# A quantizer's last pass, its token units and its squares are moved between VectorE, ScalarE and GpSimd

## What was changed

The quantizer's last pass (block values times their scale) goes from VectorE to GpSimd (rescale, behind the square of the next unit); scl has three buffers, and the scale is made by another VectorE instruction. All twelve remaining token units are prepared in attention, 80 units in place of 72, and GpSimd normalizes them; feed forward has none. In feed forward the squares are GpSimd's, and VectorE rounds unit k-1 before it scales unit k. The old semaphore qo is split into q (VectorE's last pass) and f (rescale); load waits on q, put on f.

```diff
-X_ATT = [0, 1, 3, 4]
-X_FFN = [5, 7, 8, 9, 11, 12, 13, 15]
+X_ATT = [0, 1, 3, 4, 5, 7, 8, 9, 11, 12, 13, 15]
...
             def load(k):
-                e.wait_ge(s_qo, k - 2)
+                e.wait_ge(s_q, k - 2)
                 e.dma_start(out=win[k % 3][:, 0:UNITS[k][3]], in_=unit_rows(k)).then_inc(d_win[k % 3], 16)
             def put(k):
                 kind, i, c0, cl = UNITS[k]
-                e.wait_ge(s_qo, k + 1)
+                e.wait_ge(s_f, k + 1)
...
                 if k == UNIT_OF[("d", 0, 0)]:
                     e.wait_ge(s_sco, event(VO_AT[3]) + 1)
+                    load_xqT(0)
                 put(k)
                 if k + 3 < KF:
                     load(k + 3)
-            load_xqT(0)
...
# GpSimd
+            def rescale(k):
+                F = UNITS[k][3]
+                NB = F // 16
+                dst, done, before = out_of(k)
+                e.wait_ge(s_q, k + 1)
+                if before:
+                    e.wait_ge(done, before)
+                e.tensor_tensor(out=dst[:, 0:F].rearrange("p (b w) -> p b w", w=16),
+                                in0=Mb[k % 2][:, 0:F].rearrange("p (b w) -> p b w", w=16),
+                                in1=scl[k % 3][:, 0:NB].unsqueeze(2).broadcast_to([128, NB, 16]),
+                                op=ALU.mult).then_inc(s_f, 1)
...
                 cl = UNITS[k][3]                       # square(k)
                 e.wait_ge(s_w, k + 1)
-                e.wait_ge(s_qo, k)
+                e.wait_ge(s_f, k - 1)
...
+            def load_normal(k):
+                t = UNITS[k][1]
+                e.wait_ge(d_win[k % 3], 16 * (loads_before(k) + 1))
+                e.tensor_scalar(out=win[k % 3][:, :], in0=win[k % 3][:, :], scalar1=rstd[:, t:t + 1],
+                                scalar2=nmr[:, t:t + 1], op0=ALU.mult, op1=ALU.add).then_inc(s_xn, 1)
...
                     square(k)                          # attention
+                    if k > KA:
+                        rescale(k - 1)
+                    if UNITS[k + 2][0] == "x":
+                        load_normal(k + 2)
+            rescale(KF - 1)
             divide(13)
...
             divide(15)
...
+            for k in range(KF, NU):                    # feed forward
+                _, t, c0, _ = UNITS[k]
+                square(k)
+                if k > KF:
+                    rescale(k - 1)
+                if c0 == 0 and t >= 2:
+                    store(t - 2)
...
# ScalarE, feed forward
-                if k > KF:
-                    square(k - 1)
-            square(NU - 1)
...
# VectorE, attention
                     if UNITS[k][0] == "x":
-                        load_normal(k)
+                        v.wait_ge(s_xn, k - KA + 1)
                     else:
                         v.wait_ge(d_win[k % 3], 16 * (loads_before(k) + 1))
-                    to_grid(k)
+                    block_max(k)
+                    inverted = block_inverse(k, block_scale(k))
                     if k > KA:
-                        from_grid(k - 1)
+                        round_off(k - 1, round_up(k - 1))
+                    to_unit(k, inverted)
```

More of the change, by code:

```diff
@@ L49 @@
     UNITS += [("h", _t, c0, cl) for c0, cl in HGR]
-    if _t < len(X_FFN):
-        UNITS.append(("x", X_FFN[_t], 0, D))
 NU = len(UNITS)
@@ L169, in build_program @@
     eps = at("eps", [128, 1], F32, R5)
+    sixth = at("sixth", [128, 1], F32, R5 + 1472)
     negB = at("negB", [128, 8], F32, R5 + 32)
@@ L173, in build_program @@
     bm = at("bm", [128, 64], F32, R5 + 320)
-    scl = [at(f"scl{i}", [128, 64], F32, R5 + 576 + 256 * i) for i in range(2)]
+    scl = [at(f"scl{i}", [128, 64], F32, (R5 + 576, R5 + 832, R2 + 16384)[i]) for i in range(3)]
     rcp = at("rcp", [128, 64], F32, R5 + 1088)
@@ L201, in build_program @@
     s_sco, s_exp, s_av, s_ev, s_rec, s_ctx = [sem(n) for n in ("sco", "exp", "av", "ev", "rec", "ctx")]
-    s_dv, s_w, s_mp, s_ma, s_qo = [sem(n) for n in ("dv", "w", "mp", "ma", "qo")]
+    s_dv, s_w, s_mp, s_ma, s_q, s_f, s_xn = [sem(n) for n in ("dv", "w", "mp", "ma", "q", "f", "xn")]
     s_gu, s_sil, s_h, s_dn, s_out = [sem(n) for n in ("gu", "sil", "h", "dn", "out")]
@@ L314, in _ @@
                 put(k)
-                if k + 3 < NU and UNITS[k + 3][0] == "x":
-                    load(k + 3)
                 if kind == "h" and c0 == HGR[2][0] and t + 2 < 16:
@@ L326, in _ @@
             e.memset(selk[:], 0.5).then_inc(s_prep, 1)
+            e.memset(sixth[:], 1.0 / (6.0 * GRID)).then_inc(s_prep, 1)
             e.memset(latN[:].rearrange("p (k m) -> p k m", m=128)[:, :, 0:64], 1.0).then_inc(s_prep, 1)
@@ L337, in _ @@
                                     scalar2=nmr[:, t:t + 1], op0=ALU.mult, op1=ALU.add).then_inc(s_apply, 1)
+                if p >= 1 and 2 * (p - 1) in X_NOW:
+                    rescale(X_NOW.index(2 * (p - 1)))
                 if p == 1:
@@ L386, in square @@
                 e.wait_ge(s_w, k + 1)
-                e.wait_ge(s_qo, k)
+                e.wait_ge(s_f, k - 1)
                 e.tensor_tensor(out=Mb[k % 2][:, 0:cl], in0=win[k % 3][:, 0:cl], in1=win[k % 3][:, 0:cl],
                                 op=ALU.mult).then_inc(s_mp, 1)
+            def load_normal(k):
[3 more added lines that the diff above has]
+                                scalar2=nmr[:, t:t + 1], op0=ALU.mult, op1=ALU.add).then_inc(s_xn, 1)
+            load_normal(KA)
+            load_normal(KA + 1)
             for it in range(16):
@@ L417, in _, with store @@
                 e.dma_start(out=xo[t][:, :], in_=x_tok[t * 128:(t + 1) * 128, :]).then_inc(d_xo[t], 16)
-            for t in range(16):
+            def store(t):
                 e.wait_ge(s_out, t + 1)
                 e.dma_start(out=o_out[t * 128:(t + 1) * 128, :], in_=xo[t % 2][:, :]).then_inc(d_st[t % 2], 16)
-                if t + 2 < 16:
-                    e.wait_ge(d_st[t % 2], 16 * (t // 2 + 1))
-                    e.dma_start(out=xo[t % 2][:, :], in_=x_tok[(t + 2) * 128:(t + 3) * 128, :]).then_inc(d_xo[t % 2], 16)
+            for k in (KF - 2, KF - 1):
+                e.wait_ge(out_of(k)[1], out_of(k)[2] + 16)
+            for k in range(KF, NU):
[5 more added lines that the diff above has]
+                    store(t - 2)
+                if c0 == HGR[1][0] and t >= 2:
+                    e.wait_ge(d_st[t % 2], 16 * (t // 2))
+                    e.dma_start(out=xo[t % 2][:, :], in_=x_tok[t * 128:(t + 1) * 128, :]).then_inc(d_xo[t % 2], 16)
+            rescale(NU - 1)
+            store(14)
+            store(15)
             e.wait_ge(d_st[0], 128)
@@ L489, in chunk @@
                     norm(n0, None)
-            e.wait_ge(s_prep, 4)
+            e.wait_ge(s_prep, 5)
             e.wait_ge(s_con, 3)
@@ L639, in square @@
                 if k >= 2:
-                    e.wait_ge(s_qo, k - 1)
+                    e.wait_ge(s_f, k - 1)
                 e.activation(out=Mb[k % 2][:, 0:cl], in_=win[k % 3][:, 0:cl], func=AF.Square).then_inc(s_ma, 1)
@@ L679, in _ @@
             for k in range(KF, NU):
[L680 to L687, removed]
-                if k > KF:
-                    square(k - 1)
-            square(NU - 1)
+                _, t, c0, _ = UNITS[k]
+                for ci in (c0 // 512, c0 // 512 + 1):
+                    cg, cl = 6 * t + ci, HCH[ci][1]
+                    e.wait_ge(s_gu, cg + 1)
+                    if cg >= 2:
+                        e.wait_ge(s_h, cg - 1)
+                    e.activation(out=gs[cg % 2][:, 0:cl], in_=psS[cg % 3][:, 0:cl], func=AF.Silu).then_inc(s_sil, 1)
         @blk.vector
@@ L695, in _, with blocks, block_max @@
             dv = Count()
-            def to_grid(k):
+            def blocks(k):
                 F = UNITS[k][3]
[L701 to L704, removed]
+                return win[k % 3][:, 0:F].rearrange("p (b w) -> p b w", w=16)
+            def block_max(k):
+                v.tensor_reduce(out=bm[:, 0:UNITS[k][3] // 16], in_=blocks(k), axis=AX.X, op=ALU.max,
@@ L705, in to_grid, with block_scale @@
                                 apply_absolute_value=True).then_inc(s_dv, 1)
                 v.wait_ge(s_dv, dv.up())
[L707 to L712, removed]
+            def block_scale(k):
+                NB = UNITS[k][3] // 16
+                if k >= 3:
+                    v.wait_ge(s_f, k - 2)
+                v.scalar_tensor_tensor(out=scl[k % 3][:, 0:NB], in0=bm[:, 0:NB], scalar=6e-12,
+                                       in1=sixth[:, 0:1].broadcast_to([128, NB]), op0=ALU.max,
+                                       op1=ALU.mult).then_inc(s_dv, 1)
+                return dv.up()
@@ L713, in to_grid, with block_inverse, to_unit @@
+            def block_inverse(k, ready):
+                NB = UNITS[k][3] // 16
+                v.wait_ge(s_dv, ready)
+                v.reciprocal(rcp[:, 0:NB], scl[k % 3][:, 0:NB]).then_inc(s_dv, 1)
+                return dv.up()
+            def to_unit(k, ready):
```

(47 more changed lines are left out.)

## The computation

```python
def fp4_quant_dequant(x):                       # blocks of 16 along the last dim
    xb = x.reshape(shape[:-1] + (shape[-1] // 16, 16))
    scale = jnp.maximum(jnp.max(jnp.abs(xb), axis=-1, keepdims=True) / 6.0, 1e-12)
    idx = jnp.searchsorted(_MID, jnp.abs(xb / scale))
    return (_GRID[idx] * jnp.sign(xb) * scale).reshape(shape)
...
xn = _layernorm(x)
# attention: q = xn Wq^T; latent = xn Wkv_down^T (64 wide); k, v from the latent; 8 heads; Wo
gate, y = fp4_linear(xn, w_gate), fp4_linear(xn, w_up)      # 1024 -> 2816
ffn = fp4_linear(silu(gate) * y, w_down)                    # 2816 -> 1024
x = x + attention(xn) + ffn
```

## Baseline

| what | before |
|---|---|
| median of 3 runs (lowest to highest) | 1351.51 us (1345.44 to 1427.09) |
| the profiled execution, and its span | 1345.94 us, 1344.4 us |
| busy: TensorE, VectorE, ScalarE, GpSimd | 76%, 79%, 52%, 21% of the span |
| GpSimd busy in the last 550 us | under 5% |
| evictions of the context sums (line 817), 15 of them | first at 268.1, last at 786.9 us: 37.06 us apart |
| VectorE's scale operation (line 707), mean | 0.61 us in 230 to 940 us, 0.20 us after 960 us |
| ScalarE's exponential (line 674) | 512 of 1.16 us, 517.7 us busy |

### Its profile

One profiled execution on the slowest core, in us unless ns is written; L12 is line 12 of the kernel. 1 busy time (PEld: TensorE's weight loads), 2 busy tenths in 40 slices (PEclk: granted clock), 3 DMA queues, 4 the chain that ended last, 5 costly groups with the idle time before them and its releaser, 6 DMA issues.

```text
span 1344.4 us, 18840 instructions; the slowest of 8 cores (1337.1 to 1344.4 us)
## 1 busy us (share of the span) xinstructions
PE 1018.9 (76%) x6074; PEld 433.0 (32%) x6074; DVE 1062.1 (79%) x1252; ACT 699.2 (52%) x776; POOL 283.4 (21%) x279
## 2 busy tenths in 40 slices
PE   1256667688686767687776747999999999999993
PEld 0133322222222222222222213444444444444441
DVE  4765328989989898989989858999999977777771
ACT  1244459889797979799797922222222212121120
POOL 2344222233333333333333330000000000000000
PEclk9777989999898989999898969999999999999997
DMA  7644283343333344544433422232332222232211
GB/s 226 225 166 143 69 154 102 94 109 97 95 103 103 103 103 103 111 105 104 99 92 94 97 66 73 57 85 84 85 84 85 85 64 61 71 81 77 69 53 45
DMA packets 171552, 131.81 MB, mean 98 GB/s; under 512 B 144704, under 2 KB 145856, under 8 KB 171456
## 3 DMA queue, kind: packets, MB, share of 16 engines
q1 hardware_dynamic: 159088, 104.97, 30.0%
q0 software_dynamic: 12368, 25.63, 7.0%
HBM read 88.76 MB, written 12.71 MB: 75 GB/s over the span
## 4 chain that ended last, share of the span: by engine, by line
PE 34%; DVE 32%; issue 19%; ACT 8%; DMA 2%; SPq 1%; POOL 1%; DVEq 1%; ACTq 0%; POOLq 0%
PE psC L538 7%; DVE win L725 7%; DVE win L727 7%; PE psC L587 6%; PE psS L567 6%; DVE bm L704 6%; PE psS L570 6%; ACT P L674 6%; DVE rcp L710 3%; PE psS L509 3%; DVE scl L707 3%; PE psS L453 3%; DVE win L841 2%; PE psC L580 1%; DMA xr<-x_tok 1%
## 5 line engine op out<-in xcount | busy, mean ns | idle before, releaser
L674 ACT ACTIVATE P<-psS,negB 128x1024 bf16<-128x1024 f32 x512 | 517.7, 1160 | 67.5 <-PE psS L511 67.3
L538 PE MATMUL psC<-P,latN 128*64 128x512 bf16 x2048 | 282.1, 395 | 148.1 <-ACT P L674 86.1
L687 ACT ACTIVATE gs<-psS 128x512 f32<-128x512 f32 x96 | 53.8, 561 | 332.7 <-PE psS L570 292.8
L388 POOL TENSOR_TENSOR Mb<-win 128x1024 bf16<-128x1024 f32 (+1 forms) x72 | 133.5, 1854 | 410.1 <-DVE wqo L732 379.6
L538 PEld LDWEIGHTS psC<-P,latN 128*64 128x64 bf16 x2048 | 115.5, 111 | 315.0 <-issue 277.1
L567 PE MATMUL psS<-WgT,xqT 128*128 128x512 bf16 (+1 forms) x768 | 172.3, 368 | 44.4 <-DVE win L841 27.4
L570 PE MATMUL psS<-WuT,xqT 128*128 128x512 bf16 (+1 forms) x768 | 171.5, 367 | 0.0
L725 DVE SCALAR_TENSOR_TENSOR win<-Mb,win 128x1024 f32<-128x1024 bf16 (+1 forms) x132 | 155.4, 1177 | 19.9 <-ACT Mb L641 19.5
L727 DVE SCALAR_TENSOR_TENSOR win<-Mb,win 128x1024 f32<-128x1024 bf16 (+1 forms) x132 | 155.3, 1177 | 14.8 <-DVE win L725 1.4
L712 DVE SCALAR_TENSOR_TENSOR win<-win,rcp 128x1024 f32<-128x1024 f32 (+1 forms) x132 | 155.6, 1179 | 13.8
L509 PE MATMUL psS<-qT,latT 64*128 64x512 bf16 x512 | 155.4, 383 | 10.0 <-ACT P L674 6.9
(11 more groups left out here) (77 smaller groups left out, 726.9 us busy)
## 6 DMA issues: line engine op xcount, KB each, us to landing
xr<-x_tok SPq DMA_DIRECT2D x16, 1024.0 KB, 6.8
win<-Wg SPq DMA_DIRECT2D x22, 512.0 KB, 3.7
win<-Wu SPq DMA_DIRECT2D x22, 512.0 KB, 4.0
Wq_f<-Wq SPq DMA_DIRECT2D x4, 2048.0 KB, 15.4
win<-Wd SPq DMA_DIRECT2D x16, 512.0 KB, 4.1
xo<-x_tok POOLq DMA_DIRECT2D x16, 512.0 KB, 3.5
o_out<-xo POOLq DMA_DIRECT2D x16, 512.0 KB, 3.1
win<-x_tok SPq DMA_DIRECT2D x12, 512.0 KB, 3.9
```

What stands on the lines that cost most here:

```text
L538: mm = e.matmul(psC[a * 64:(a + 1) * 64, n * 512:(n + 1) * 512], latN[:, w0:w0 + 64], P[(2 * g + a) % 4][:, c * 512:(c + 1) * 512], start= ...
L674: e.activation(out=P[(2 * g + a) % 4][:, :], in_=psS[ev % 3][:, :], func=AF.Exp, bias=negB[:, h:h + 1], scale=SCALE).then_inc(s_exp, 1)
```

## On the chip

The kernel now needs 2.6% more time.

| what | before | after |
|---|---|---|
| median of 10 runs (lowest to highest) | 1350.8 us (1345.44 to 1427.09) | 1385.78 us (1379.74 to 1470.81) |
| ratio to before | | 1.026, 95% interval 1.0236 to 1.0284 |
| the profiled execution, and its span | 1345.94, 1344.4 us | 1383.86, 1382.3 us |
| busy: VectorE, GpSimd | 1062.1, 283.4 us | 971.6, 635.8 us |
| last eviction of the context sums (psC into sraw) | 787.5 us | 858.7 us |

What follows compares the result with a forecast made beforehand. The prediction took a two-unit loop through GpSimd's rescale and the sync queue to bound attention: 50 us more there, 23 us less in feed forward, from 1346 us about 1373, said as 1376 us, 8 times in 10 between 1335 and 1412.

Steps and rivals of the forecast that it cites:

- The mechanism: In attention, units end on GpSimd's rescale, and the new loop through put and load, 7.85 us a unit, eats the gain.
- central step: Attention's sync queue issues the load of unit k+3 only behind the put of unit k, which waits for GpSimd's rescale.
- The size of the loop: Attention, scaling to scaling: square 1.9, rescale 2.0, put 1.3, landing 4.0, VectorE 6.1 plus 0.4; 15.7 us for two units.
- the scale operation's wait: In VectorE's unit work, the change ends this wait, 0.86 us to 0.20, helping a unit fall to about 6.1 us.
- The attention's sum: Attention: 62 x 7.85 + 8 narrower x 6.8 + 10 token units x 10.2 = 643 us against 593, 50 more.
- Feed forward's sum: Feed forward: 27 us won on eight tiles, some 8 by the earlier token load, about 12 lost; 23 us less.
- the two side terms: Feed forward: some 8 us won by earlier token load, about 12 lost while GpSimd finishes the last softmax inverses.
- the way to the other side: Attention: loads stay hidden, VectorE's 6.1 us sets the pace, kernel ends near 1270 us; faster by over 2% given 0.18.

## Review

### Why the prediction was right

The kernel was predicted slower, 1376 us, and took 1385.8, with a ratio of 1.026 to before (interval 1.0236 to 1.0284). The mechanism was as predicted. That the total came within 10 us is in part luck: attention grew by 21 us more than was put, and feed forward shrank by 10 us more.

**The main cause** is an order of issues on the sync queue. It issues the load of unit k+3 behind the put of unit k, and since the change the put waits for GpSimd's rescale, which stands behind the square of unit k+1. So the load became part of a loop over two units: square, rescale, put, load, VectorE's work. In attention VectorE waited 80 us for loads. With nothing changed but the load issued ahead of the put, the kernel took 1331.6 us in place of 1385.8, and these waits were gone. This was the prediction's central step, and it held. The swap takes away the wait for the rescale and the put's own issue of 1.2 us at once; the runs do not part the two.

**The size of the loop** was put at 7.85 us a unit and measured at 8.28. For two units that is 16.55 us where 15.7 was put. GpSimd's square and rescale (1.88 and 1.92 us) and the landing (4.0 us from the load's issue to VectorE's start) were near what was said. Two terms were too small, by about 0.5 us each in the chain read. The put and the hand-over to the load took 1.77 us (592.36 to 594.13), put at 1.3; in the unit behind it they took 1.40. And VectorE's own work, put at 6.1 us and 0.4 for hand-overs, took 7.0 from the block maximum of a landed unit (598.10) to the start of its square (605.14). The prediction took it, without a reason given, that the scale operation's wait would end, 0.86 us to 0.20; in the change another instruction makes the scale. The wait did not end: on average over 300 to 760 us it took 1.11 us in the changed kernel against 0.70 before, as this group of the changed kernel's instructions shows (busy us, mean ns, idle us before):

```profile
L773 DVE SCALAR_TENSOR_TENSOR win<-Mb,win 128x1024 f32<-128x1024 bf16 x54 | 77.2, 1429 | 0.0
...
L747 DVE SCALAR_TENSOR_TENSOR scl<-bm,sixth 128x64 f32<-128x64 f32 x53 | 59.0, 1114 | 9.5 <-DVE bm L739 9.5
```

The instruction changed, but it still meets a GpSimd instruction that runs, and is held until that ends; so is the first rounding pass above it. Before, GpSimd ran little but the square beside the units, and only the scale operation was held by it.

**The attention's sum** was put at 50 us more. The last eviction came 71 us later: 64 from the 15 steps (37.3 us each before, counted from the first of all sixteen evictions at 227.8 us, and 41.5 after) and 7 before the first. The times from square to square in the changed kernel's trace show where the other 21 us lie. The twelve intervals of token units, most of them put at 10.2 us, took 111 us, 7 less than put. The 59 of wide weight units took 8.21 us each on average, 0.36 more than the 7.85 put, which is 21 us. The eight that end at a narrower unit took 7.6 us, put at 6.8, which is 6 us. Together that is 20 of the 21 us.

**Feed forward's sum** was put at 23 us less and measured at 33. The first tiles fell from 33.6 to 30.2 us as was said. Of the two side terms, 8 us won by an earlier token load and 12 lost while GpSimd finishes the softmax inverses, both can be seen. The first tile's gate began 10.4 us behind the last eviction before (797.9 us) and 5.0 us ahead of it after (853.7), so the earlier load gave 15 us. But TensorE then waited 8.3 us for VectorE's product and 8.1 us for the second tile's tokens, whose load comes behind the last inverse, by the chain of waits of after:

```profile
883.30 1.16 POOL qT L394
884.58 5.99 DMA xqT<-xq_scr
...
890.81 1.86 PE psS L608 x4
```

So the second tile's gate began 32.1 us behind the last eviction, where it had been 32.2 before (819.7): the two terms cancel, and were put at 4 us dearer. The 33 us all lie behind that point. The second tile's gate and up took 21.6 us in place of 30.9, in which TensorE had waited 9.0 us for VectorE; from the first down projection (850.6 us before, 912.4 after) to the end it is 24 us less, near the 27 put for the tiles. The windows (PE, weight load, VectorE, ScalarE, GpSimd busy us, clock, DMA share, GB/s) of before and then of after:

```profile
818.00:1083.00 265.00, 238.43 (x1133) 111.76 (x1131) 242.98 (x283) 57.08 (x80) 6.38 (x12) 0.97 0.29 77
1083.00:1292.00 209.00, 208.13 (x1020) 99.82 (x1021) 162.37 (x195) 41.19 (x61) 7.46 (x14) 1.00 0.25 68
```

```profile
892.00:1330.00 438.00, 435.57 (x2089) 209.02 (x2131) 311.44 (x364) 48.94 (x87) 167.16 (x114) 1.00 0.30 65
```

In this stretch TensorE is busy 99% of the time, where it had been busy 90% in the first of the two windows of before, with VectorE at 92%. So the squares moved to GpSimd held nothing up there; their own price was not tried apart.

**The parts apart.** With the last pass of the attention's units put back on VectorE, and the token units and feed forward left as changed, the kernel took 1347.3 us, the time of before (ratio 0.9995). There attention ended 38 us later than before and the rest was 36 us shorter. So the rest of the change, the eight token units moved out of feed forward and the squares given to GpSimd there, is together an even trade, and the whole loss is the moved pass as it was placed.

**Why the pass did not pay even without the loop.** With the load first a unit took 7.54 us; with the pass on VectorE 7.78. Of the 1.23 us taken from VectorE a fifth was won, since the first rounding pass rose from 1.16 to 2.31 us: it starts while GpSimd rescales and ends about a microsecond after that. With the load first and only a quarter of each rescale done, so that three quarters of the quantized values stay unwritten, the pass was back at 1.16 us, the unit at 6.38, and the kernel at 1250.6 us in one execution. That is the way to the other side that the prediction named (about 1270 us): it needs the loads hidden and VectorE free of GpSimd at once, and the change gave neither.

### What to carry to other kernels

Work that is given to an idle engine is judged by who waits for its end: follow each semaphore that it now sets to the queue that waits on it, and to what stands behind that wait in the same queue. A DMA queue that issues both stores and prefetches in the order of its program should issue the prefetch first, if it can be released earlier. And before a pass goes from VectorE to GpSimd, look at which of VectorE's instructions will run beside it: here four fifths of the pass came back as waiting.

### What the runs showed of the hardware

A VectorE scalar_tensor_tensor whose operands lie in SBUF did not run beside a GpSimd tensor operation that was under way: the 1024-column pass of 1.16 us took 2.31, and the 64-column scale of 0.23 us took 0.88 with the load first and 1.80 in the changed kernel, each ending about 0.1 or, for the long pass, 1.1 us after GpSimd's instruction. The block maximum (1.21 us) and the reciprocal (0.55 us), with one tensor input, kept their times beside the same GpSimd instructions. The Trainium skill, "SBUF — State Buffer", says in the section "Who interferes with whom" that a VectorE instruction with two SBUF inputs contends with a GpSimd instruction that reads SBUF, and in "Summary: rules for kernel authors" that the second one to issue fully blocks until the first finishes. The traces here agree, with the numbers above, also where the second input is one broadcast column. Two tensor inputs are not the only case that was held: the scale operation of before, a tensor_scalar with one tensor input, took 0.20 us alone, and 0.86 beside the square that ends at 539.00 (537.12 and 1.88 us in the earlier trace rows):

```profile
538.20 0.86 DVE L707 TENSOR_SCALAR scl<-bm 128x64 f32<-128x64 f32 x1
```

The sync queue took 1.2 us and more to issue a transposing put in attention and 0.3 to 0.5 us for a plain load, so a load behind such a put is late by that issue as well.
